# Down products of the first block inside the fourth group's scan, on eight cores

### What does this kernel compute?

```python
# x (32, 128, 2048); one causal convolution of length 2048 per channel h, as a sum over 64 complex modes
K = 2.0 * einsum('hn,hnl->hl', Ct, exp(dtA[:, :, None] * arange(length))).real
y = irfft(rfft(u, 2 * L) * rfft(K, 2 * L))[..., :L] + u * D[:, None]
y = y * (arange(L)[None, :] < length[:, None])
# a quantized FFN over the rows of y (H = 2048, I = 1024), q = round(x * inv / scale), scale = max|x * inv| / 127
gate_out = (qg @ w_gate.T) * sg * s_wgate
up_out = (qu @ w_up.T) * su * s_wup
inter = clip(silu(gate_out) * up_out, -10, 10).astype(bfloat16)
qi, si = dynamic_quant(inter, inv_inter)
out = x + (qi @ w_down.T) * si * s_wdown
```

### Which lines change?

- `down(0, 0)` and `down(0, 1)` move from behind `gate_up(1, 1)` to behind `gate_up(1, 2)`, and carry scan steps 1 and 2 of group 3; `down(0, 2)` and `down(0, 3)` move behind `turn_q(2, 1)`, ahead of `within(3, 0)`. All four write the two `mm_ps` banks in turn. `turn_b(3)` and `states(3)` move forward around `gate_up(1, 1)`, and scan steps 3 to 5 lie in `gate_up(1, 3)`.
- The x tiles of the last two channels go to `xo` instead of the staging tile, so they don't wait for earlier ones to be used; the first two residual tiles, which also lie in `xo`, wait for those channels instead. The Toeplitz table of group 3 goes to `d_last` instead of `tab_t` and is asked for ahead of all residuals, instead of after `down(0, 3)`.
- VectorE, ScalarE and GpSimd take the work of group 3 and block 1 in another order, with `result(0, n)` spread over the scan.
- In the first group's scan one `spread` product moves one step ahead of `within(0, 0)`.

```diff
@@ -169,7 +169,8 @@
...
         x_slots += [rows_room]
-        SLOT = (0, 1, 2, 3, 4, 5, 6, 7, 0, 1, 8, 0, 1, 0, 1, 0)
+        x_slots += [xo[:, n, :] for n in range(2)]
+        SLOT = (0, 1, 2, 3, 4, 5, 6, 7, 0, 1, 8, 0, 1, 0, 9, 10)
@@ -180,7 +181,7 @@
...
         tab_t1 = d_last[:, :].rearrange("p (a b c) -> p a b c", a=CPG, b=2)
-        tab_t_of = [(tab_t1 if g == 1 else tab_t[:, :, :, :]).rearrange("p a b c -> p a (b c)").rearrange(
+        tab_t_of = [(tab_t1 if g % 2 else tab_t[:, :, :, :]).rearrange("p a b c -> p a (b c)").rearrange(
             "p a (i v) -> p a i v", v=2) for g in range(GROUPS)]
@@ -281,7 +282,7 @@
...
         gu_ps = [SS + YY] + [MM + YY] * (GROUPS - 1)
-        dn_ps = [SS + MM] + [MM + YY] * (TAIL - 1) + [SS + MM, YY + SS + MM]
+        dn_ps = [MM + MM] + [MM + YY] * (TAIL - 1) + [SS + MM, YY + SS + MM]
@@ -339,7 +340,7 @@
         tt_in = [sem(f"tt_in{s}") for s in range(2)]
-        x_in = [sem(f"x_in{s}") for s in range(2 * CPG + 1)]
+        x_in = [sem(f"x_in{s}") for s in range(2 * CPG + 3)]
         d_step = sem("d_step")
@@ -401,6 +402,9 @@
...
                     sp.wait_ge(spread_done, ROWS)
+                if SLOT[n] > 8:
+                    sp.wait_ge(spread_done, SPREADS)
                 if slot_before(n) >= 0:
@@ -415,9 +419,9 @@
...
                     sp.wait_ge(o_out[n], 16 * m)
-                elif n == 0:
-                    sp.wait_ge(spread_done, SPREADS)
+                elif n < 2:
+                    sp.wait_ge(u_lo, 3 * CPG + 3 + n)
                 elif n == 2:
@@ -465,17 +469,15 @@
...
             load_x(2, CPG - 1)
-            residual(0, 0)
-            residual(0, 1)
+            sp.wait_ge(s_done, 3 * CPG)
             for c in range(CPG):
                 load_x(3, c)
-            residual(0, 2)
-            residual(0, 3)
+            sp.wait_ge(d_ready, GROUPS - 2)
+            load_t(3)
+            for n in range(4):
+                residual(0, n)
             store(0, 0)
             store(0, 1)
-            sp.wait_ge(dn_done, 4)
-            load_t(3)
             store(0, 2)
@@ -682,9 +684,9 @@
...
             low_part(3, 3)
+            rotation(3)
             weighted(1, 0)
             weighted(1, 1)
-            rotation(3)
             rounded_up(2)
@@ -862,10 +864,10 @@
...
             high_states(0, 4)
+            spread(1)
             high_c_half(1, 0, d1_ready, c1_hi)
...
             high_states(0, 6)
-            spread(1)
             high_c_half(1, 1, d1_ready, c1_hi)
@@ -917,22 +919,26 @@
...
             y_rows(2, 3)
+            high_c(3)
             turned_q(1, 1)
             rounded_inner(0)
-            high_c(3)
-            turned_inner(0)
             high_part(3, 2)
             high_part(3, 3)
+            turned_inner(0)
+            high_b(3, 0)
+            high_b(3, 1)
             silu(1, 0)
             silu(1, 1)
-            high_b(3, 0)
-            high_b(3, 1)
+            high_states(3, 0)
+            high_states(3, 1)
             rounded_gate(2)
-            for n in range(4):
-                high_states(3, n)
-            turned_q(2, 0)
-            for n in range(4, STATES):
-                high_states(3, n)
+            high_states(3, 2)
+            high_states(3, 3)
+            turned_q(2, 0, 0, 1)
+            high_states(3, 4)
+            turned_q(2, 0, 1, 2)
+            high_states(3, 5)
+            high_states(3, 6)
             turned_q(2, 1)
@@ -1397,27 +1403,25 @@
...
             scaled(2, 0)
+            low_b(3, 0)
+            low_b(3, 1)
             dve.wait_ge(qT_done, 8)
...
             gate(1, 1)
-            result(0, 0)
-            result(0, 1)
-            low_b(3, 0)
-            low_b(3, 1)
+            low_states(3, 0)
             largest(2, 0)
             scale(2, 0)
+            low_states(3, 1)
             largest(2, 1)
             scale(2, 1)
-            low_states(3, 0)
-            result(0, 2)
-            low_states(3, 1)
-            result(0, 3)
             low_states(3, 2)
+            result(0, 0)
             low_states(3, 3)
             up(1, 0)
+            low_states(3, 4)
+            result(0, 1)
             inner(1, 0)
-            low_states(3, 4)
             low_states(3, 5)
@@ -1426,6 +1430,8 @@
...
             scale_inner(1)
+            result(0, 2)
+            result(0, 3)
             dve.wait_ge(qiT_done, 4)
@@ -1515,7 +1521,7 @@
...
-                    pe.wait_ge(o_ready, 2)
+                    pe.wait_ge(qiT_sb, 2)
                 if g > 0:
@@ -1659,6 +1665,8 @@
...
+                if m == 1:
+                    pe.wait_ge(o_ready, 4)
                 if m == TAIL:
@@ -1671,14 +1679,17 @@
...
-            def down(m, n):
+            def down(m, n, steps={}):
                 if n == 0:
...
-                if m == 0 and n >= 2:
-                    pe.wait_ge(g_scaled, n + 1)
+                if m == 0 and n < 2:
+                    pe.wait_ge(g_scaled, n + 3)
+                elif m == 0:
+                    pe.wait_ge(o_ready, n - 1)
                 if m == TAIL and n >= 2:
@@ -1694,6 +1705,9 @@
...
                                      start=(k == 0), stop=(k == KIN - 1))
+                    if k in steps:
+                        double(*steps[k])
                 last.then_inc(dn_done, 1)
@@ -1743,11 +1757,11 @@
...
             double(0, 3)
+            spread(12, 13)
+            double(0, 4)
             within(0, 0)
-            double(0, 4)
+            double(0, 5)
             within(0, 1)
-            double(0, 5)
-            spread(12, 13)
             from_states(0, 0)
@@ -1789,19 +1803,18 @@
...
             turn_inner(0)
+            turn_b(3)
             gate_up(1, 1)
-            down(0, 0)
-            down(0, 1)
-            turn_b(3)
+            states(3)
+            gate_up(1, 2, {5: (3, 0)})
+            down(0, 0, {0: (3, 1)})
+            down(0, 1, {2: (3, 2)})
+            turn_q(2, 0)
+            gate_up(1, 3, {0: (3, 3), 7: (3, 4), 14: (3, 5)})
+            turn_q(2, 1)
             down(0, 2)
             down(0, 3)
-            states(3)
-            gate_up(1, 2, {3: (3, 0), 9: (3, 1), 15: (3, 2)})
-            turn_q(2, 0)
-            gate_up(1, 3, {2: (3, 3), 10: (3, 4)})
-            turn_q(2, 1)
             within(3, 0)
-            double(3, 5)
             within(3, 1)
```

### What did one profiled run look like?

The page is one execution under the profiler, slowest core; times in us unless marked ns, Lnnn a source line. Parts: engine busy times, 40 slices in busy tenths (PEclk is TensorE's granted clock), DMA queues, the critical chain, the costliest instruction groups (busy, mean ns, idle before and its releaser), DMA issues.

```text
span 206.7 us, 3591 instructions; the slowest of 8 cores (196.8 to 206.7 us)
## 1 busy us (share of the span) xinstructions
PE 180.2 (87%) x1368; PEld 102.8 (50%) x1368; DVE 140.5 (68%) x295; ACT 91.7 (44%) x169; POOL 83.7 (40%) x106
## 2 busy tenths in 40 slices
PE   1999697969969999898896599998999999999980
PEld 0333184447545498355662256466744545544440
DVE  6999996965994322969939059955299956258550
ACT  2499963545676383246572313355601254310200
POOL 7649405203965935940562560300000070040970
PEclk9999999999999999999999669999999999999997
DMA  2999994999999999999999211886004795000565
GB/s 67 188 158 236 187 191 86 163 178 209 153 215 189 171 205 154 173 152 155 174 189 211 98 51 55 148 163 92 6 0 101 121 210 179 0 2 3 120 182 104
DMA packets 14711, 28.11 MB, mean 136 GB/s; under 512 B 1740, under 2 KB 4060, under 8 KB 14438
## 3 DMA queue, kind: packets, MB, share of 16 engines
q0 software_dynamic: 5344, 12.58, 40.4%
q1 hardware_dynamic: 9350, 15.29, 32.5%
HBM read 36.24 MB, written 4.22 MB: 196 GB/s over the span
## 4 chain that ended last, share of the span: by engine, by line
PE 47%; DMA 26%; DVE 10%; SPq 6%; ACT 4%; issue 4%; POOL 0%; POOLq 0%
DMA wd<-w_down 17%; PE y_ps L1635 10%; DMA inv_gu<-x_conv 9%; PE mm_ps L1635 7%; PE s_ps L1695 6%; PE y_ps L1695 3%; PE mm_ps L1695 3%; DVE amax L1265 3%; PE y_ps L1576 3%; PE y_ps L1563 3%; SPq L448 2%; PE tp_ps L1612 2%; PE s_ps L1635 2%; PE s_ps L1540 2%; SPq L406 2%
## 5 line engine op out<-in xcount | busy, mean ns | idle before, releaser
L648 POOL TENSOR_SCALAR xs<-xs,rs 128x2048 f32<-128x2048 f32 x4 | 7.9, 1970 | 50.6 <-DVE rs L1274 50.6
L1258 DVE TENSOR_TENSOR xs<-tp_ps,inv_gu 128x1024 f32<-128x1024 bf16 x16 | 18.6, 1218 | 9.3 <-PE tp_ps L1593 9.3
L1635 PE MATMUL y_ps<-wu,qT 128*128 128x512 bf16 x96 | 22.0, 379 | 0.0
L1635 PE MATMUL mm_ps<-wg,qT 128*128 128x512 bf16 x96 | 21.4, 379 | 0.0
L1265 DVE TENSOR_REDUCE amax<-xs 128x1 f32<-128x2048 f32 x8 | 18.2, 2276 | 0.0
L1695 PE MATMUL s_ps<-wd,tab_t 128*128 128x512 bf16 (+1 forms) x48 | 13.0, 435 | 4.4 <-DMA wd<-w_down 4.4
L770 ACT ACTIVATE qT<-tp_ps 128x1024 bf16<-128x1024 int16 x14 | 13.7, 1020 | 6.3 <-PE tp_ps L1612 6.1
L736 ACT ACTIVATE xst<-s_ps,sign 128x128 f16<-128x128 f32 x21 | 7.7, 365 | 18.2 <-PE s_ps L1540 16.5
L1136 DVE SCALAR_TENSOR_TENSOR xst<-s_ps,sign,xst 128x128 f16<-128x128 f32 x21 | 7.3, 347 | 11.8 <-ACT xst L736 11.8
L643 POOL TENSOR_TENSOR q_gate<-q_gate,sw_u 128x512 f32<-128x512 f32 x8 | 10.0, 1272 | 11.9 <-ACT q_gate L777 11.9
L1635 PEld LDWEIGHTS mm_ps<-wg,qT 128*128 128x128 bf16 x96 | 9.3, 98 | 10.6
(11 more groups left out here) (245 smaller groups left out, 399.2 us busy)
## 6 DMA issues: line engine op xcount, KB each, us to landing
wu<-w_up POOLq DMA_DIRECT2D x4, 1024.0 KB, 42.0
wg<-w_gate POOLq DMA_DIRECT2D x3, 1024.0 KB, 18.4
wd<-w_down POOLq DMA_DIRECT2D x3, 1024.0 KB, 26.1
x_stage<-x_conv SPq DMA_DIRECT2D x9, 256.0 KB, 9.7
inv_gu<-x_tok SPq DMA_DIRECT2D x2, 1024.0 KB, 10.5
out<-inv_gu SPq DMA_DIRECT2D x7, 256.0 KB, 4.1
tab_t<-kpad SPq DMA_DIRECT2D x3, 512.0 KB, 6.3
qT<-x_conv SPq DMA_DIRECT2D x4, 256.0 KB, 9.7
```

The source lines that it names most:

```text
L648: pool.tensor_scalar(xs[:, 1, :], xs[:, 1, :], rs[:, 1:2], ROUND, ALU.mult, ALU.add).then_inc(t_ready[1], 1)
L1258: last = dve.tensor_tensor(out=xs[:, g, part], in0=tp_ps[:, half, :], in1=inv_gu[:, g, part], op=ALU.mult)
L1635: last = pe.matmul(gu_ps[m][n], qT[:, g, k, :], w[:, k, 512 * half:512 * half + 512], start=(k == 0), stop=(k == NB - 1))
```

### How long did it take before?

| | before |
|---|---|
| measured time, median of 3 runs | 207.28 us (207.03 to 207.59) |
| the profiled execution's own time | 208.5 us |
| its span on the slowest core (core 3) | 206.7 us |
| PE busy | 180.2 us (87%) |
| DVE busy | 140.5 us (68%) |
| ACT, POOL busy | 91.7 us (44%), 83.7 us (40%) |
| chain that ended last | PE 47%, DMA 26% (of it `wd<-w_down` 17%), DVE 10% |

### What was expected?

TensorE was taken to set the pace, starved by the wait for the last down weights. 207.3 - 7.4 (idle and slow clock) - 0.5 (scan waits) + 0.3 (new waits) = 199.7 us, between 198.0 and 202.8 us.

### Did it help?

The kernel now needs 2.7% less time.

| | before | after |
|---|---|---|
| measured time, median | 207.44 us (207.03 to 207.62, 4 runs) | 201.88 us (200.26 to 203.02, 4 runs) |
| ratio to before | | 0.973 (95% interval 0.966 to 0.980) |
| span of the profiled execution | 206.7 us | 198.7 us |
| its own time | 208.5 us | 200.26 us |
| chain that ended last: PE, DMA, DVE | 47%, 26%, 10% | 52%, 14%, 13% |

The account below looks back on a forecast made before the run.

Parts of the forecast that it names:

- Wait of 4.4 us filled with other work: After `gate_up(1, 1)`: 7.3 us of other TensorE work goes ahead of the first down product, removing 4.41 us of idle time.
- Clock, 2.95 us: First down products behind the gap: 6.57 us instead of 3.62 at a clock lowered by the gap; 2.95 us would go.
- Longer fillers in the scan, 0.5 us: Scan steps: longer filler work on TensorE would save perhaps 0.5 us of short waits.
- 0.3 us of new waits: VectorE, full from 107.5 to 113.5 us, fits in two table parts; `silu` precedes ScalarE's first state copy: 0.3 us cost.
- The table's 0.5 MB delaying the weights by up to 2.9 us: DMA queues: the fourth Toeplitz table shares them at 179 GB/s, up to 2.9 us, just about using the 3 us slack.
- All of one core's gain passed on to the time: The sum: 7.4 us of idle and slow time on TensorE is taken in full off the kernel's 207.3 us.
- Core 0, which ended at 196.8 us, as a sign that the others can get there: Core 0 waited only 1.7 us, kept its clock and ended at 196.8 us, so 199.7 us is in reach for others.
- The other side, two gaps with a lowered clock and 208.5 us: Weights pushed past 119 us while `states(3)` waits for VectorE: two gaps, each with lowered clock, 208.5 us; slower had chance 0.03.

### Why was the prediction right on the wait and the clock, and 2 us too low?

The prediction was 199.7 us, between 198.0 and 202.8 us, faster with a chance of 0.95. The measured time is 201.88 us: 5.6 us less than before, where 7.6 us were forecast.

The main cause of the gain is that TensorE no longer waits for the last down weights. Before, seven of eight cores stood 2.8 to 5.0 us at that place and the eighth 1.7 us, and on six of the eight the product behind the wait ran 5.06 to 6.57 us instead of 3.6 us. With the wait taken away in the old order and the old rooms (five of eight blocks of the weights not loaded, and others read in their place), the kernel took 0.975 (0.969 to 0.981) of the time before; the whole change took 0.973 (0.966 to 0.980).

- **Wait of 4.4 us filled with other work: right.** The first down product was said to be wanted 3 us after the weights land, because table, states and an up product come ahead of it. In the changed kernel it starts at 120.2 us on core 3, with no wait, and the weights were there by 115.4 us; over the eight cores they were 3.2 to 7.9 us early.
- **Clock, 2.95 us: right as a mechanism.** The product behind the wait took 6.57 us on core 3 at a granted clock of 0.50, the level of 1.2 GHz, and 3.62 us where TensorE had been busy up to it. Empty matmuls in the gap gave 3.62 or 3.63 us on seven cores. The kernel with them took 0.995 (0.991 to 0.9985) of the time before, 1.1 us less where 3 us were expected. The size was that of one core: the six slowed products lost between 1.4 and 2.95 us. The Trainium skill, "TensorE: Matmul & The Clock Gate", Part 1, has the array throttled by default and released by activity, at 1.2 and 2.4 GHz; the trace of this place agrees: on core 3 the clock was 1.00 up to 115 us, 0.67 in the next microsecond with TensorE idle since 111.8 us, 0.50 under the product and 0.91 again between 122 and 123 us.
- **Longer fillers in the scan, 0.5 us, against 0.3 us of new waits: no net gain is seen.** From the start of `gate_up(1, 0)` to the end a core takes 94.0 to 94.3 us with the new order, and the same with the old one and no wait. The two sides were not measured apart.
- **The table's 0.5 MB delaying the weights by up to 2.9 us: wrong.** With the new rooms and the new order of SyncE's loads alone the latest core got its weights at 117.1 us against 117.5 us, and the kernel took 0.991 (0.987 to 0.994) of the time before. The step looked at the table alone. The same edit moved two residual tiles and two x tiles away from the weights' first stretch: on core 2 the weights' queue moved 2.85 MB instead of 2.28 MB between 60 and 80 us, and then 2.90 MB instead of 3.11 MB between 80 and 100 us, beside 0.90 MB of SyncE's loads. So 0.90 MB of other loads took 0.21 MB from the weights. The Trainium skill, "DMA: Bandwidth & Descriptors", Queues, rings and completion order, has each DMA engine take turns between the queues that have work for it. The trace agrees as to the turns lost (0.21 MB); the weights still did not land later, because they were ahead by then.
- **All of one core's gain passed on to the time: this is the step that made the sum 2 us too large, as far as the runs show.** The sum took 7.4 us off the median time because core 3 lost 7.4 us in one execution. But the time is that of the slowest core, and for the cores that come last the wait had absorbed lateness. With 1.7 us of empty work ahead of that point in the kernel before, cores that started `gate_up(1, 0)` up to 5.1 us apart got their weights at most 2.2 us apart; the last, at 109.4 us, waited 0.55 us and ended with the others, and the kernel took no longer. After the change nothing absorbs it: in the profiled execution every core ends 94.0 to 94.3 us after that start. The same delay made the changed kernel 1.8 us longer, though with intervals that overlap. In the two profiled executions the last core started at 104.4 and 104.6 us, which is early: in the four others without a delay, of kernels that are the same or nearly so up to there, it was 104.7, 106.6, 106.8 and 107.8 us. 94.1 + 104.6 gives the 198.7 us of span; the median of 201.88 us, 1.6 us more than the profiled execution, would need a last start near 106.2 us (an estimate from these numbers). How late the last core was in the unprofiled runs is not known.
- **Core 0, which ended at 196.8 us, as a sign that the others can get there: misread.** It ended early also because it was early: it started `gate_up(1, 0)` at 100.9 us, 2.5 to 3.5 us ahead of the four slowest cores.
- **A part of core 3's loss was no part of the change.** From its first down product to the end it took 90.5 us, against 86.0 us without a wait and with full clock; 2.95 us of this is the clock, and the remaining 1.5 us lies in its last stores to memory, which took up to 7.4 us to land, against 4.5 us after. The sum left them out, rightly. It also means that comparing the spans of the two profiled executions, 206.7 and 198.7 us, overstates the gain: 8.0 us, against 5.6 us in the medians. The one before (208.5 us) lay above all four measured runs, the one after (200.26 us) was the fastest of its four.
- **The other side, two gaps with a lowered clock and 208.5 us: did not come.** On core 3 the states found their table 1.9 us early, and the weights were there 4.8 us early.

Whether the time of the changed kernel also spreads more from run to run is not shown. Four runs each gave 0.6 us before and 2.8 us after, but eleven and twelve runs of the kernel before on two other chips spread over 2.1 and 1.8 us.

What stays open: why the kernel before became 1.7 us shorter, and not equal, when TensorE was made late. Shorter waits with less loss of clock would fit, but were not tried by themselves. Open is also what makes a core late ahead of 100 us.

### What carries over to other kernels?

A wait for a transfer is worth its length and also the slower matmuls behind it, so put into it work that is needed anyway, chosen from what is ready. Read the gain on every core, not on the slowest alone: where the wait ended at the time of a transfer it hid how late the last cores came, and once it is gone the latest core sets the time. Count then on less than one core's wait and slow product (5.6 us came of 7.4 us here), and look for the next microsecond where cores fall behind, here ahead of 100 us.

### What did the runs show of the hardware?

- A gap doesn't lead to one price. A first product behind a wait of 2.81 us ran at full speed (3.63 us) and one behind 1.95 us took 5.31 us; behind 4.41 us it took 6.57 us and behind 4.95 us 5.06 us. The price of a wait of a few microseconds was anything from 0 to 2.95 us.
- The clock can fall after the gap is over. Behind the wait of 1.95 us it was granted at 1.00 through the idle time and the first half microsecond of the product, and stood at 0.50 two microseconds after the product had started.
- A busy share of 1.0 of the DMA engines is no rate. In the kernel before, with the weights nearly alone, the cores moved 149 to 170 GB/s between 80 and 100 us at a share of 1.01 to 1.10; with SyncE's loads beside the weights 179 to 203 GB/s at 1.01 to 1.06. Core 3 of the changed kernel moved 390 GB/s at 1.02 between 115 and 116 us, when SyncE's residual tiles were nearly all that was left.
- The two kinds of loads differ in price: on core 2 with the new rooms, between 80 and 100 us, the weights' queue took 89.6% of the engines' time for 2.90 MB and SyncE's 15.1% for 0.90 MB, about half as much for each MB. So the rate at a full share depends on the mix.
